# Gate stage: the pass of the loop holds eight tiles in place of four

## What was changed

`UN`, the number of steps in one pass of the loop, goes from 4 to 8. The number of gx buffers, which was `UN` too, gets a name of its own and stays at 4. The loop then runs 6 passes in place of 14, and 16 steps in place of 8 are unrolled behind it. The counts in the semaphore waits follow `UN`.

```diff
-UN = 4
+UN = 8
+GX = 4
...
-        gx = [sb(f"gx{j}", [P, L]) for j in range(UN)]
+        gx = [sb(f"gx{j}", [P, L]) for j in range(GX)]
...
-                                               gx[f % UN][:, (8 * e + s) * 96:(8 * e + s + 1) * 96], ident[:])
+                                               gx[f % GX][:, (8 * e + s) * 96:(8 * e + s + 1) * 96], ident[:])
...
-                    pool.tensor_tensor(o[:], o[:], gx[(k - 1) % UN][:], ALU.mult).then_inc(S["product_done"], 1)
+                    pool.tensor_tensor(o[:], o[:], gx[(k - 1) % GX][:], ALU.mult).then_inc(S["product_done"], 1)
...
-                    wait(pool, "product_done", i, s_ - UN)
+                    wait(pool, "product_done", i, s_ - GX)
...
-                    pool.tensor_scalar(gx[s_ % UN][:], x[s_ % 2][:], rstd[:], nb[:], ALU.mult, ALU.add).then_inc(S["gx_ready"], 1)
+                    pool.tensor_scalar(gx[s_ % GX][:], x[s_ % 2][:], rstd[:], nb[:], ALU.mult, ALU.add).then_inc(S["gx_ready"], 1)
```

More of the change, by code:

```diff
@@ L1620, in step @@
                         if on(FREQ):
-                            taps_in = pe.matmul(dst[0:TAPS * G, a, 0:HB], lhs_u[:], gx[f % UN][:, t:t + HB], start=True, stop=True)
+                            taps_in = pe.matmul(dst[0:TAPS * G, a, 0:HB], lhs_u[:], gx[f % GX][:, t:t + HB], start=True, stop=True)
                         if on(OUT):
@@ L1759, in step @@
                     wait(dve, "gsum_filled", i, g - 2, per=3)
-                    dve.tensor_tensor(image(gated[g % 2][:]), image(gx[g % UN][:]),
+                    dve.tensor_tensor(image(gated[g % 2][:]), image(gx[g % GX][:]),
                                       gates[:, 0:H].rearrange("p (h o) -> p h o", o=1).broadcast_to([P, H, W]), ALU.mult
@@ L1805, in step @@
                 if on(FREQ):
-                    gf = image(gx[f % UN][:])
+                    gf = image(gx[f % GX][:])
                     dve.tensor_reduce(cols[:], gf.rearrange("p h w -> p w h"), X, ALU.add).then_inc(S["cols_ready"], 1)
```

## The program it belongs to

```python
# L1: b*32 groups of cg = 32 channels, images of 48 x 48
gx = x.reshape(bg, cg, h, w)
x_h, x_w = gx.mean(axis=3), gx.mean(axis=2)               # row and column means
hw = einsum('oc,bcl->bol', w1, concat(x_h, x_w)) + b1
gated = gx * sigmoid(xh_g) * sigmoid(xw_g)
x1 = (gated - mu) / sqrt(var + eps) * gn_gamma + gn_beta   # per channel
dw = depthwise 3x3 convolution of gx, + b_dw
x2 = einsum('oc,bchw->bohw', w_pw, dw) + b_pw
fm = abs(rfft2(gx, norm='ortho')).mean(axis=-1)            # then resized to h x w
freq_feat = fmap[:, None] * w_fp.sum(axis=1) + b_fp
s1, s2 = softmax(x1.mean over the image), softmax(x2.mean over the image)
wts = einsum('bc,bchw->bhw', s1, x2) + einsum('bc,bchw->bhw', s2, x1)
out = gx * sigmoid(wts[:, None] + freq_feat)
```

## The kernel as it stood

| | |
|---|---|
| time, median of 3 runs | 20534.88 us |
| time of the profiled execution | 20536.47 us |
| its span | 20534.7 us |
| TensorE busy over the span | 15245.0 us (74%) |
| VectorE busy over the span | 17614.5 us (86%) |
| TensorE busy, 18800 to 19300 us | 477.51 of 500 us |
| VectorE busy, 18800 to 19300 us | 437.63 of 500 us |
| ScalarE busy, 18800 to 19300 us | 274.30 of 500 us |
| GpSimd busy, 18800 to 19300 us | 213.93 of 500 us |
| first and last start of a tile's gx (L1979) | 18227.7 and 20438.6 us |

### One profiled run, no edit

The page is one execution under the profiler, slowest core; times in us unless marked ns, Lnnn a source line. Parts: engine busy times, 40 slices in busy tenths (PEclk is TensorE's granted clock), DMA queues, the critical chain, the costliest instruction groups (busy, mean ns, idle before and its releaser), DMA issues. The chain is left out here.

```text
span 20534.7 us, 236079 instructions
## 1 busy us (share of the span) xinstructions
PE 15245.0 (74%) x59692; PEld 5843.0 (28%) x59692; DVE 17614.5 (86%) x14540; ACT 11476.0 (56%) x16181; POOL 15969.0 (78%) x5612
## 2 busy tenths in 40 slices
PE   5566666676666666666666777766766799989999
PEld 3311111111111111111111111111111355556666
DVE  4399999999999999999999999999999422258888
ACT  6656666666666666666666666666666211135555
POOL 3399999999999999999999999999999433324444
PEclk8766666666666666666666666666666899999999
DMA  3377777777777777777777777777777433322323
GB/s 161 145 179 173 179 177 175 179 178 174 179 174 179 177 175 180 177 175 178 174 179 177 174 180 177 175 178 174 179 178 175 122 112 112 111 84 110 115 109 111
DMA packets 1440396, 3295.82 MB, mean 161 GB/s; under 512 B 295153, under 2 KB 518148, under 8 KB 1403908
## 3 DMA queue, kind: packets, MB, share of 16 engines
q1 hardware_dynamic: 1438980, 3279.77, 61.4%
HBM read 2555.89 MB, written 700.71 MB: 159 GB/s over the span
## 5 line engine op out<-in xcount | busy, mean ns | idle before, releaser
L662 POOL TENSOR_TENSOR dbu<-du,bb 128x1536 f32<-128x1536 f32 x3072 | 10535.6, 3442 | 1023.4 <-DVE h L766 1003.5
L766 DVE TENSOR_TENSOR_SCAN h<-psum_da,dbu 128x768 f32<-128x768 f32 (+1 forms) x6144 | 10484.5, 1743 | 194.0 <-ACT psum_da L572 166.9
L572 ACT ACTIVATE psum_da<-delta,a_neg 128x768 f32<-128x768 f32 x6144 | 5519.0, 903 | 5071.2 <-DVE h L766 5019.6
L773 DVE TENSOR_TENSOR h<-h,psum_c 128x1536 f32<-128x1536 f32 x2304 | 3982.6, 1729 | 1.0 <-PE psum_c L409 1.0
L426 PE MATMUL psum_y<-h,fold 128*32 128x384 f32 x24576 | 3648.8, 704 | 1.3 <-DVE h L773 1.1
L409 PE MATMUL psum_c<-parts,pick 96*128 96x384 bf16 x2304 | 990.4, 430 | 3379.2 <-DVE h L773 3377.6
L670 POOL TENSOR_TENSOR h<-h,cb 128x1536 f32<-128x1536 f32 x768 | 2439.1, 3176 | 0.0
L1231 PE MATMUL proj_psum<-proj_y,proj_w 128*128 128x384 f32 x6144 | 1990.8, 486 | 17.2 <-ACT proj_y L1307 17.2
L409 PEld LDWEIGHTS psum_c<-parts,pick 96*128 96x128 bf16 x2304 | 232.5, 101 | 5671.6 <-DVE h L773 5589.3
L1274 DVE SCALAR_TENSOR_TENSOR proj_xin<-proj_psum,proj_bias,proj_xin 128x768 f32<-128x768 f32 x192 | 195.4, 1018 | 1523.7 <-PE proj_psum L1231 1523.7
L417 PE MATMUL psum_y<-u,diag_d 128*128 128x384 f32 x1536 | 1099.2, 869 | 531.7 <-DVE z L781 531.7
(11 more groups left out here) (240 smaller groups left out, 20316.2 us busy)
## 6 DMA issues: line engine op xcount, KB each, us to landing
delta<-delta_spill SPq DMA_DIRECT2D x1536, 384.0 KB, 7.0
du<-delta_spill SPq DMA_DIRECT2D x1536, 384.0 KB, 12.5
bb<-bc_spill SPq DMA_DIRECT2D x6144, 96.0 KB, 2.5
delta_spill<-delta SPq DMA_DIRECT2D x384, 384.0 KB, 2.8
delta_spill<-du SPq DMA_DIRECT2D x384, 384.0 KB, 3.3
cb<-bc_spill SPq DMA_DIRECT2D x1536, 96.0 KB, 2.5
xs<-normed_input SPq DMA_DIRECT2D x640, 192.0 KB, 3.3
norm_x<-in_x SPq DMA_DIRECT2D x64, 1152.0 KB, 14.0
```

The lines of the kernel that those rows point to most:

```text
L572: act.activation(psum_da[k % DA_RING][:, 1:LC + 1], delta4[k // DS % 2][:, b, :], ACT.Exp, scale=a_neg[:, g * DB + b:g * DB + b + 1]).then ...
L662: pool.tensor_tensor(dbu[k // 2 % DBU_RING][:, :, 1:LC + 1], du4[k // DS % 2][:, b:b + 2, :], spread(bb[g][:], 2, LC), ALU.mult).then_inc( ...
L766: dve.tensor_tensor_scan(hk[:, t:LC + 1], psum_da[k % DA_RING][:, t:LC + 1], dbu[k // 2 % DBU_RING][:, k % 2, t:LC + 1], 0.0, ALU.mult, AL ...
L773: dve.tensor_tensor(h[:, g * DB:(g + 1) * DB, t:t + HB], h[:, g * DB:(g + 1) * DB, t + 1:t + 1 + HB], spread(psum_c[:, 0:HB], DB, HB), ALU ...
```

## Timing with the edit

The kernel needs nearly the same time, 0.22% less.

The changed kernel takes 20488.4 us (median of 13 runs, 20474.42 to 20495.66) against 20532.88 us (20524.68 to 20537.84) for the kernel before in the same comparison: 44.5 us less, ratio 0.9978 with a 95% interval of 0.9969 to 0.9986.

The account below looks back on a forecast made before the run. The prediction took TensorE and the chain through it to set the gate stage's pace, unchanged per step. Eight jumps fewer at 6.3 us save 50 us: 20534.9 - 50 = 20485 us, range 20470 to 20508.

Parts of the forecast that it names:

- eight jumps fewer: Gate-stage loop: 13 jumps back become 5; at 6.3 us each this saves 50 us on the path setting the end.
- the engines together: Gate-stage loop: the engines jump back to its start less often, 5 times in place of 13; one boundary costs 6.3 us.
- instructions that come late behind the jump: First step of each gate-stage pass: reading of TensorE's 2.77 us gap, in which no semaphore is waited for.
- 2.77 us of gap: First step of each pass, after 15 matmuls of L1592: TensorE stop called "issue", part of the 6.3 us per jump.
- 33 slow matmuls: Behind the gap: 7.35 us, 223 ns each against 117 ns, read as lost clock; counted as 33 x 0.106 us.
- Its second count: Gate-stage step times: eight steps with two boundaries take 286.0 us against 273.4 at 34.2 each, so 6.3 us per boundary.
- Leaving the loop is free: Gate stage, loop exit near 20313 us: costs nothing visible, as TensorE is busy all of that slice at clock 1.00.
- the pace of the ordinary steps: Gate-stage steps without a loop boundary: 34.2 us each, set by TensorE and its chain, should stay after the change.

## Review

### Why the prediction was nearly right, and where it was not

**The cause: TensorE's jumps back to the start of the loop.** The forecast said that eight jumps fewer, at 6.3 us each, take 50 us off, to 20485 us. The time fell by 44.5 us, from 20532.9 to 20488.4 us, with an interval on the ratio (0.9969 to 0.9986) that means 29 to 64 us. That it is the jumps, and how many, was shown by two kernels: with four steps in a pass as before but only 5 jumps the kernel took 20485.8 us, and with no loop in the gate stage, so no jump, 20460.7 us, both beside 20533.3 us for the kernel before. The time from the first tile to the last in the traces gives (2210.9 - 2160.3) / 8 = 6.3 us and (2210.9 - 2129.4) / 13 = 6.3 us for a jump. The long intervals less the ordinary ones give 6.5 us. The medians give 47.5 / 8 = 5.9 and 72.6 / 13 = 5.6 us for these two kernels and 44.5 / 8 = 5.6 us for the changed one. Part of that gap shows in the profiled pair without a loop: of the 81.5 us saved between the first tile and the last, 74.3 us are left in the whole execution, because the first tile started 3.9 us later and the stretch behind the last one took 3.2 us longer.

**Whose jumps.** The forecast spoke of the engines together, and read the loss from TensorE's chain. With TensorE alone on eight steps in a pass the kernel took 20479.5 us, and with the other four engines alone on eight steps 20531.7 us. So the cost is TensorE's, and the four others' jumps cost next to nothing: with TensorE alone on eight steps, the intervals in which only the others jump took 34.3 us on average, those without any jump 33.9. At its jumps TensorE stops for 1.4 to 2.8 us (41 jumps in five kernels) after the first 15 matmuls of the width transform, at the same place in every pass, whether a pass has four or eight steps and whatever the others do; without a jump the 48 matmuls run in one piece of 5.45 us. The forecast read the stop as instructions that come late behind the jump, and the DMA records of the traces bear that out. At each of the 41 jumps a transfer of 16 KB of kind "instruction" starts on queue 8 between 0.8 us before and 0.4 us after the beginning of the stop, and TensorE goes on 1.2 to 1.6 us after that transfer's end. Queue 8 goes with TensorE: the gate stage (from 18250 us on) has 135 such transfers in both kernels in which TensorE jumps 13 times and 113 in both in which it has eight steps in a pass, whatever the other engines have. That TensorE waits for just this transfer is read from these times. The Trainium skill, in "Runtime: NRT & Kernel Launch", section "Instruction fetch mechanics", says that a taken branch to a target outside the instructions at hand forces a fetch before the engine can go on, and that straight code streams ahead by itself; the traces agree, with a stop at each of TensorE's jumps back and none in its straight code. The place differs: the stop stands about 4.5 us behind the jump, after the first 41 transposes and matmuls of the pass, and not at the jump itself.

**What a jump is made of.** The forecast took one jump, 2.77 us of gap and 33 slow matmuls for 3.5 us. That was the longest gap of the 13, with matmuls that all ran at the slow clock. The mean gap is 2.3 us, and the 33 matmuls take 6.8 us on average against 3.7 us in a step without a jump, 3.1 us more; the long intervals are 40.57 - 34.03 = 6.5 us longer, so about 1.1 us comes further on, where the slow clock lasts into the transposes back (4.9 us on average behind a jump, 3.7 us else). The forecast left that term out and took the two others 0.5 and 0.4 us too large; it was luck that these nearly cancel. Its second count, 286.0 us for eight steps with two jumps, has all of a jump in it and did not need that luck. The largest part of the price is thus not the stop but the clock: it falls from 1.00 to 0.50 (1.2 GHz) between 1.6 us before TensorE goes on and 2.0 us after, and stays there for 10 to 14 us. That split is read from the traces; no kernel was run that had the gap without the clock's fall.

**Leaving the loop is free.** The forecast said so from one slice of the trace. With six passes of four steps the loop ends early, and the interval in which it does is an ordinary one of 34 us. This held.

**The step that did not hold in the traces: the pace of the ordinary steps.** The forecast said that a step without a jump would keep its pace. In the traces of the profiled pair these steps went from 34.0 to 33.8 us. Of the 63 us between the two traces the jumps give 49 (13 x 6.5 less 5 x 7.2 us over a step of 34.0), the ordinary steps 55 x 0.2 = 11, and the first three intervals, where the pipeline fills, 3. Whether the change shortens the ordinary steps is not shown: the profiled execution was the fastest of the 13, 14 us below the median. With TensorE alone on eight steps the ordinary ones took 34.0 us, with five jumps at four steps a pass 34.1, and with the other four engines alone on eight steps 33.8, in a kernel that gained nothing. The steps differ by the transposes back to the ring (L1605 in the kernel before), behind a wait of TensorE of 1.1 us: they take 2.8 us at a granted clock of 1.00, or 4.4 us at 0.62. In the changed kernel's trace 34 of 64 are short, in that of the kernel before 23, without any jump 21. I took the same thing for a merit of unrolled code later, expected 20420 us of the kernel without a loop, and it took 20460.7 us with steps of 34.1 us on average. What sets this pattern was not settled.

**What was not foreseen: VectorE's stop.** With eight steps in a pass VectorE stands 4.9 to 6.3 us at each of its jumps, with four at most 0.2 us. The instruction transfers differ in the same way. With four steps in a pass of the engines other than TensorE, none runs on queue 14 in the loop once its first pass is through. With eight they run there all through it, and at each of VectorE's ten stops in the two kernels that have them one ends 1.6 to 1.7 us before VectorE goes on. Where TensorE jumped too it cost nothing that showed: with the other four engines alone on eight steps, TensorE's five jumps under such a stop took intervals of 40.5 us on average, its eight others 40.6. A stop of VectorE where TensorE does not jump was not measured. In the changed kernel they are 41.2 us, against 40.6 us with VectorE left at four, 3 us in five jumps; whether that is its doing stays open, since the medians of those two kernels (20488.4 and 20479.5 us) have intervals that overlap.

### What to carry to other kernels

Look for a piece called "issue" in the middle of an engine's uninterrupted run, at equal distances, with a DMA transfer of kind "instruction" in it: here that was the jump back of a loop, and on the engine that sets the pace it can be priced as the long interval minus the ordinary one, times the jumps. Price what follows the gap as well, since the clock lost in it can cost more than the gap. Change the pass length of the pacing engine alone where loops are independent: a longer pass gave nothing on the other four engines, and gave VectorE a stop at its jump that it had not had.

### What the runs showed of the hardware that I had not expected

- Stops of 1.4 to 2.8 us were each followed by a fall of TensorE's clock to 0.50 for 10 to 14 us, so the 33 matmuls behind it took 7.3 us in most passes in place of 3.7.
- In each of these stops an instruction transfer of 16 KB ran on DMA queue 8, and TensorE went on 1.2 to 1.6 us after its end.
- The stop comes about 4.5 us behind the jump, after 24 transposes and 17 matmuls, not at the jump itself.
- VectorE's jump is free (at most 0.2 us) with four steps in a pass and costs it 4.9 to 6.3 us of standing with eight. The Trainium skill, in "Runtime: NRT & Kernel Launch", section "Instruction fetch mechanics", ties the stop to whether the target is still within the instructions at hand. The two pass lengths agree with it: from 18500 to 20300 us there were 0 instruction transfers on queue 14 with four steps and 48 with eight.
- The fully straight gate stage settles in a cycle of three steps, 34.5, 33.8 and 34.1 us, with two slow sets of transposes in each.
